# Weighing the dense experts' activated blocks in pairs, with upward products three blocks ahead

## What was changed

VectorE skips the even blocks. At each odd block it waits for that block's GELU and multiplies two neighbouring places of the ring by the chunk's weights in one instruction of 1024 elements a partition, the weights read twice by broadcasting; it then counts two blocks as done. The wait for the weights moves to the chunk's odd block. In the order of the dense experts the upward product stands three blocks ahead of the downward one; the shared expert keeps two.

```diff
-LOOK = 2
+LOOKS = (3, 2)
@@ order()
         for n, (c0, c1) in enumerate(((0, CHUNKS),) if m == 0 else SHARED):
-            for i in range(NT[m] * c0 - LOOK, NT[m] * c1):
-                if i + LOOK < NT[m] * c1:
-                    c = (i + LOOK) // NT[m]
+            for i in range(NT[m] * c0 - LOOKS[m], NT[m] * c1):
+                if i + LOOKS[m] < NT[m] * c1:
+                    c = (i + LOOKS[m]) // NT[m]
                     until([(("W", 1, c), 8), (("T", 0, c), 6)] if m == 0 else [(("P1", 3, c), 8)])
-                    emit(("up", m, i + LOOK))
+                    emit(("up", m, i + LOOKS[m]))
@@ VectorE's steps
                     h = HB[:, i % HRING[m], :]
-                    if m == 0 and j == 0:
+                    if m == 0 and j == 1:
                         v.wait_ge(emptied, BANK["T", 0, c])
+                    if m == 0 and j % 2 == 0:
+                        continue
                     v.wait_ge(act_done[m], i + 1)
                     if m == 0:
-                        v.tensor_tensor(h, h, WT[:, tokens(c)], ALU.mult).then_inc(hidden, 1)
+                        h = HB[:, (i - 1) % HRING[0]:(i - 1) % HRING[0] + 2, :]
+                        v.tensor_tensor(h, h, WT[:, tokens(c)].unsqueeze(1).broadcast_to([P, 2, CHUNK]), ALU.mult).then_inc(hidden, 2)
```

## The program it belongs to

```python
topw, topi = jax.lax.top_k(probs, TOPK)
topw = topw / (topw.sum(-1, keepdims=True) + 1e-08)
combine = jnp.sum(jax.nn.one_hot(topi, E, dtype=probs.dtype) * topw[..., None], axis=-2)
h1 = jnp.einsum('bsd,edf->ebsf', mla_out, w1) + b1[:, None, None, :]
h1 = jax.nn.gelu(h1, approximate=False)
h2 = jnp.einsum('ebsf,efd->ebsd', h1, w2) + b2[:, None, None, :]
moe_out = jnp.einsum('bse,ebsd->bsd', combine, h2)
return hs + 0.3 * moe_out
```

## Where the time went without the edit

| | before |
|---|---|
| time, median of 3 runs | 2038.14 us (2037.69 to 2041.52) |
| the profiled execution: its own time, its span | 2036.89 us, 2035.1 us |
| TensorE matmuls (PE), busy | 1746.0 us, 86% |
| ScalarE (ACT), busy | 1486.3 us, 73% |
| VectorE (DVE), busy | 911.6 us, 45% |
| GpSimd (POOL), busy | 569.5 us, 28% |
| weighing of the blocks, line 1676 | 128 instructions, 998.4 to 1267.6 us |

### Profiler output for the unedited kernel

One profiled execution on the slowest core, in us unless ns is written; L12 is line 12 of the kernel. 1 busy time (PEld: TensorE's weight loads), 2 busy tenths in 40 slices (PEclk: granted clock), 3 DMA queues, 4 the chain that ended last, 5 costly groups with the idle time before them and its releaser, 6 DMA issues.

```text
span 2035.1 us, 34537 instructions
## 1 busy us (share of the span) xinstructions
PE 1746.0 (86%) x11590; PEld 642.1 (32%) x11590; DVE 911.6 (45%) x3060; ACT 1486.3 (73%) x1735; POOL 569.5 (28%) x683
## 2 busy tenths in 40 slices
PE   4898998898888888888899898788887889988991
PEld 1222222222222112221244343223222256665640
DVE  4254334233200101020267777536756477465377
ACT  3999989999999999999744444688877644433420
POOL 2221222221100010000002423333463733666074
PEclk9999999999999999999999999899999899999995
DMA  4534445453321011100001312333324133344222
GB/s 105 179 111 159 141 149 169 131 191 109 117 66 32 24 32 25 33 25 24 1 0 42 129 42 78 110 101 100 105 80 163 51 103 91 114 113 117 70 58 61
DMA packets 145236, 180.69 MB, mean 89 GB/s; under 512 B 18971, under 2 KB 118683, under 8 KB 139163
## 3 DMA queue, kind: packets, MB, share of 16 engines
q1 hardware_dynamic: 130771, 116.93, 19.9%
q0 software_dynamic: 14240, 60.84, 8.4%
HBM read 79.27 MB, written 98.44 MB: 87 GB/s over the span
## 4 chain that ended last, share of the span: by engine, by line
PE 37%; ACT 24%; issue 15%; DVE 11%; POOL 10%; DMA 2%; SPq 1%; DVEq 0%; POOLq 0%; ACTq 0%
ACT PR L834 23%; PE PS L1028 10%; PE PS L1008 5%; POOL expert_rows L778 5%; PE PS L1042 5%; PE PS L1070 5%; PE PS L1093 3%; POOL PR L789 2%; PE PS L1110 2%; PE PS L948 2%; PE PS L1158 2%; POOL WT L789 2%; PE PS L1100 1%; POOL PR L769 1%; DVE PR L1676 1%
## 5 line engine op out<-in xcount | busy, mean ns | idle before, releaser
L834 ACT ACTIVATE PR<-PS 128x1536 f32<-128x1536 f32 (+1 forms) x972 | 1196.2, 1406 | 87.2 <-PE PS L1008 86.1
L1028 PE MATMUL PS<-PR,VG 128*32 128x512 f32 (+3 forms) x5632 | 712.1, 584 | 38.1 <-POOL PR L769 19.1
L1008 PE MATMUL PS<-QG,KG 32*128 32x512 bf16 (+4 forms) x2816 | 375.4, 376 | 125.9 <-ACT PR L834 102.2
L1008 PEld LDWEIGHTS PS<-QG,KG 32*128 32x128 bf16 (+1 forms) x2816 | 95.6, 92 | 666.6 <-ACT PR L834 546.1
L1325 DVE COPY OSB<-PS 128x512 f32<-128x512 f32 x32 | 22.1, 690 | 430.3 <-PE PS L1028 429.0
L1028 PEld LDWEIGHTS PS<-PR,VG 128*32 128x32 f32 x5632 | 117.8, 109 | 220.5 <-issue 177.7
L725 POOL MEMSET VG<- 128x1024 f32 x37 | 35.1, 950 | 514.6 <-PE PS L1028 514.6
L1070 PE MATMUL PS<-PR,MW 128*128 128x512 f32 x304 | 158.2, 604 | 18.7 <-DVE PR L1676 15.5
L901 ACT ACTIVATE PR<-PS,b 128x512 f32<-128x512 f32 x128 | 87.4, 686 | 114.8 <-PE PS L1042 114.7
L778 POOL DMA_INDIRECT expert_rows<-WT,IDX x128 | 126.6, 989 | 101.7 <-DVE IDX L1417 66.5
L750 POOL TENSOR_TENSOR SQ<-QKF 128x512 bf16<-128x512 f32 (+1 forms) x22 | 29.7, 1350 | 443.9 <-issue 214.8
(11 more groups left out here) (218 smaller groups left out, 1849.2 us busy)
## 6 DMA issues: line engine op xcount, KB each, us to landing
expert_rows<-WT POOLq DMA_DIRECT2D x42, 1024.0 KB, 5.6
KG<-k_rows SPq DMA_DIRECT2D x64, 256.0 KB, 3.2
KG<-k_rows SPq DMA_DIRECT2D x32, 512.0 KB, 3.9
KG<-expert_rows SPq DMA_DIRECT2D x158, 64.0 KB
expert_rows<-KG SPq DMA_DIRECT2D x158, 64.0 KB
QG<-q_rows SPq DMA_DIRECT2D x64, 128.0 KB, 3.5
QG<-q_rows SPq DMA_DIRECT2D x32, 256.0 KB, 4.6
q_rows<-PT SPq DMA_DIRECT2D x16, 192.0 KB, 2.8
```

Source lines behind the costliest of these rows:

```text
L834: act.activation(PR[:, at:at + n, :], PS[:, bank:bank + n, :], ACT.Exp, scale=LAYERS[a].scale).then_inc(exped, 1)
L1008: last = pe.matmul(PS[:, slot(e) + n, col:col + CHUNK - off], KG[k][r0:r0 + rows, h // L.hps, kt * P:(kt + 1) * P], QG[k][r0:r0 + rows, h ...
L1028: last = pe.matmul(PS[32 * h:32 * h + 32, ACC, off:CHUNK], VG[:, v, kt, h, :], PR[:, (TB.at[u] + h) % RINGS[a], col:col + CHUNK - off], st ...
```

## Expected

The prediction took TensorE to bound the dense stage and summed +3.5 us (busy stretches) and -2.5 us (end of stage) to +1 us, near zero. It forecast 2039 us, 8 times in 10 between 2031 and 2046 us.

## Measured

Slower: a run takes 0.55% more time than it did.

The change makes the kernel slower: 2052.15 us (median of 8 runs, 2044.86 to 2059.59) against 2041.52 us (8 runs, 2037.48 to 2045.15), a ratio of 1.0055 with a 95% interval of 1.0038 to 1.0071, or some 11 us. The profiled execution took 2055.76 us with a span of 2054.0 us, against 2036.89 and 2035.1 us before.

The account below looks back on a forecast made before the run.

Parts of the forecast that it names:

- TensorE bounds the stage, VectorE is off the path but for a few stretches: Dense stage: downward products idle for VectorE's weighing only 12.0 us in 260 us, plus 3.50 us at the end.
- The weighings: On VectorE: weighing two blocks in one instruction saves perhaps 0.06 us a pair, 4 us in all.
- 1.49 us for two weighings in a row: On VectorE: time read from the earlier profile for two consecutive weighings, taken as undisturbed; one takes 0.69 us.
- The order in the busy stretches: About five dense-stage stretches: the second pair's first block is released some 0.7 us later, costing 3.5 us in all.
- The end of the stage: Last pair placed ahead of the last normalisation, shortening TensorE's 3.50 us wait: 2 to 3 us back.
- The strongest way to the other side: Extra lead carries TensorE through busy stretches: half of 12.0 us and most of 3.50 us vanish; faster by over 0.2%: 0.31.
- the third block makes up for the pair's later start in calm stretches: Dense stage, calm stretches: upward products three blocks ahead offset the pair's later start; no separate size given.

## Afterwards

### Why the prediction was wrong

The kernel was forecast at 2039 us, unchanged, and became some 11 us slower (ratio 1.0055, 1.0038 to 1.0071), beyond the range of 2031 to 2046 us. The main cause: VectorE skips each even block, so the weighing that used to stand between two pieces of background work stands behind both, and TensorE waits 3.1 to 4.1 us at one go in each of five busy stretches (those in which VectorE also normalises an earlier chunk), where it waited 1.8 us and, in four of them, another 0.75 us; behind those long waits its clock falls to 1.2 GHz. In the traces the longer waits are 9.0 us and the fallen clock is 9.8 us, of which the next attention gives 4.8 us back. With the weighing of single blocks put back, and the upward products still three ahead, the kernel took 2032.18 us, 0.9957 of the time before. With the pair kept in its place but weighed by two instructions it took 2052.75 us, as slow as with the fused one.

- **TensorE bounds the stage, VectorE is off the path but for a few stretches.** Right. The weighings took 7.3 us less, where 4 us were forecast, and nothing was gained by it; the time moved with TensorE's waits for the weighing, 15.5 us before, 24.4 us after, 7.0 us with single weighing three ahead. (The forecast's 1.49 us for two weighings in a row, read as undisturbed, stands beside GpSimd's work; two in a row also took 1.29 us.)
- **The order in the busy stretches, put at +3.5 us.** Mis-sized: the five stretches added 6.5 us of waiting, since the order holds in only two of them. I took each stretch as a pair, then normalisation and residual, then the next pair, with the first pair in time. Two stretches are like that, and added 0.6 us each, where 0.7 us was forecast. In the other three the pair that TensorE needs is itself behind the statistics and the normalisation: in the first of them its second GELU was done 4.7 us before it began, and it ran for 2.97 us beside GpSimd against 1.23 us alone. They added 1.5, 1.5 and 2.3 us. GpSimd's work stretches the chain ahead of the pair too; no run took it away, so its share is open.
- **The end of the stage, put at -2.5 us.** Wrong, and with the wrong sign. I put the last pair ahead of the last normalisation. But the background steps keep their place against the upward products, where the weighings stand too, and the last pair stood behind the same chain of statistics and normalisation: the wait there grew from 3.50 to 5.77 us, by 2.3 us.
- **The clock was no term of the sum, and is the largest.** From 1085 to 1260 us the granted clock was 1.00 of 2.4 GHz before and 0.93 after; behind the first wait of 4.11 us two passes of a product took 2.08 us instead of 1.02 us. With three more products set into each of the five waits, waiting and filling together came to the same 24.5 us, the clock stayed at 1.00, the stage took 289.81 instead of 299.65 us, and the kernel was back at 1.0003 of the time before. So the fallen clock cost 9.8 us; what the longer waits cost without it, 10.3 us of stage with those products, is about balanced by the shorter attention of the next point. The Trainium skill, page "TensorE: Matmul & The Clock Gate", section "HAM oscillation — how this bites in real kernels", tells of a loop whose waits for DMA bring the clock down again and again, with the loop put in another order as the remedy. This trace shows the same behind waits for VectorE, with 0.93 against 1.00 in those 175 us.
- **What the sum had no place for on the other side.** The third block ahead leaves one more slot of background work done before the next attention begins: ScalarE waited 13.1 us instead of 21.3 us for that layer's projections in the first 40 exponentials, and the attention took 350.0 instead of 354.8 us. The lead does it, whatever the weighing: with two blocks ahead these waits were 21.3 us (single weighing) and 20.1 us (pairs), and the attention took 354.8 and 357.9 us; in the four kernels with three ahead the waits were 13.0 to 14.6 us and the attention took 348.0 to 352.3 us.
- **The strongest way to the other side, 2029 us by the extra lead.** Real in part, and hidden by the pairing: three ahead without pairing gave 2032.18 us, with the waits in the stretches down from 12.0 to 4.7 us, but the one at the end only from 3.50 to 2.32 us, and with the shorter attention, which this way did not name. That the third block makes up for the pair's later start in calm stretches was right: one wait of 0.18 us is left there, while pairing with only two ahead left most pairs late by 0.4 us and gave 2092.82 us (ratio 1.0256).

In the two traces the stage's +20.1 us are then 9.0 us of waiting (6.5 in the five stretches, 2.3 at the end, 0.2 elsewhere), 9.8 us of clock and 1.3 us that I can't name. The next attention gives 4.8 us back. The 3.5 us ahead of the stage come from a part that is the same in both kernels, and the medians differ by less than the two profiled executions do.

### What to carry to other kernels

Before two steps of an engine are fused, read what its queue holds between them: the first step moves behind all of that, and its consumer waits for the sum, however little the fused instruction costs. Count a bounding TensorE's waits one by one: here two waits of 1.78 and 0.75 us left the clock at 2.4 GHz, and one of 3.14 us in the same stretch was followed by 1.2 GHz. Where an order list is generated, look up which product the background work is tied to before saying what comes first; and try a longer lead by itself: with single weighing kept, it took the kernel to 0.9957 of its time.

### What was not expected of the hardware

- In these traces GpSimd's work slows VectorE far out of proportion to the size of the instruction: with the whole change, a 128x4 multiplication took 1.87 us at 1083.18 us, when a GpSimd operation of 1.89 us had begun at 1083.14 us, and 0.16 us elsewhere; the two ended within 0.02 us of each other. A pair's weighing took 2.97 us beside GpSimd and 1.23 us alone. The Trainium skill, page "GPSIMD Engine Reference", section "1. Specifications", states that GpSimd shares its SBUF interfaces with VectorE and that they contend where a VectorE instruction has two SBUF inputs; the trace agrees, with 2.97 against 1.23 us for such an instruction.
- Fifteen products that nobody reads, set into TensorE's waits, took the changed kernel from 1.0055 to 1.0003 of the time before, with the granted clock at 1.00 instead of 0.93 from 1085 to 1260 us.
